# Perceiver kernel: self-attention weights loaded during cross attention, input copies dropped, two layer norms folded into the attention stages

## The chip, the cores and the metric

One core of one Trainium2 chip runs the whole program. Five engines work side by side on their own instruction streams: TensorE (PE; its weight loads are shown as PEld), VectorE (DVE), ScalarE (ACT), GpSimd (POOL) and SyncE (SP), which here only issues transfers. They meet through semaphores. The metric is device time in microseconds (us) for one execution, and less is better.

## The reference

Two layers act on x of 32 sequences x 64 positions x 256 features. Each step is `x = x + f(layernorm(x))`. The kernel fuses six such steps: attention over a context, a gated delta net, a mixture of experts, cross attention with biases, causal self-attention, and a quantised feed-forward. The change touches the last three:

```
x = x + _L1_xattn_ref(_layernorm(x), ctx, ctx, side, ..., pad_mask, side2d, Wq, bq, ..., Wo, bo)
x = x + _L1_attn_ref(_layernorm(x), Q, K, V, O)
x = x + _L1_ffn_ref(_layernorm(x), w_gate, w_up, w_down)

_layernorm:    m = mean(x); v = var(x); (x - m) / sqrt(v + 1e-5)
_L1_attn_ref:  q, k, v = Q x, K x, V x             # 16 heads of 64 features
               scores = q k^T, causal mask; attn = softmax(scores); out = O (attn v)
_L1_ffn_ref:   the three weight matrices are first rounded to 4 bits in blocks of 32
```

All data are float32.

## The kernel before, in words

The activations stay on the chip as X, 16 tiles of 128 rows (two sequences of 64 positions each) by 256 features. The program is a row of stages. Each stage is a block of its own: the engines meet at a barrier when it ends, and its tiles are freed.

The stages around the change, in order, are these.

- `stage_cross_attention` (names `ca_`, written out without loops). It walks 32 half tiles n, two for each tile t. SyncE feeds it: for each n it loads pad row and keys (`keys(n)`), then the values of n - 2 (`vals`). TensorE makes scores, turns probabilities over, multiplies them with the values. VectorE adds the biases and row minima (L1873), copies half of the turned probabilities (L1880) and adds the result to X (`update`, L1909).
- `stage_ln` (L83 to L93). VectorE takes statistics of 16 tiles (`bn_stats`), merges them (`bn_aggr`), ScalarE takes the root, VectorE the reciprocal. Nothing else runs.
- `stage_feature_major` (`fm`). Each tile is normalised by VectorE, turned over by TensorE and copied by ScalarE into `xnT`.
- `stage_self_attention` (names `sa_`). It works in 8 units u of two tiles (i = 2u and 2u + 1; t = 0, 1 in the unit). Each unit needs 20 projections: 8 for q, 8 for k, 4 for v. Those for unit u + 1 are spread over unit u as filler (`FILL`, `project`): 5, 5 and 3 while t = 0, then 1, 2 and 4. Even ones leave the PSUM bank by ScalarE, odd ones by VectorE (`leave`), so TensorE can't begin the next odd one before VectorE has copied the last. TensorE read its input from `xu`, a copy of a piece of `xnT` that VectorE makes at the start of a unit (`stage_x`, L2147). For a tile, VectorE masks and subtracts the maxima (`less_maxima`, L2157 to L2163), ScalarE takes the exponential, VectorE normalises (L2167 to L2171), TensorE turns the probabilities (L2045), multiplies with the values (L2068) and with `wo` (L2076), and VectorE adds the outcome to X (L2194). At t = 1 the scores (L2029, 64 + 64 small instructions) are directly followed by the product with the values (another 64 + 64). Units 0 to 5 run in a hardware loop (`Fori`), two units an iteration; units 6 and 7 are written out.
- SyncE loads the four weight matrices (1 MB each) at the start of self-attention, and TensorE waits for all of them. Behind them it loads the feed-forward weights `w_ffn`.
- Eight quantise jobs for those weights (`ffn_quantise_jobs`) run on VectorE during units 6 and 7. A half of the weights takes four: find the scales (three instructions, from L2245), multiply (L2250), round (L2251), multiply (L2252).
- `stage_ffn_weights` (`fw`) turns the quantised weights over, `stage_ln` and `stage_feature_major` follow once more, then `stage_ffn`.

Of the kernel before, what the change touches and what calls it, by code (L numbers as in the profile page):

```python
# [6 lines left out]
ALU = mybir.AluOpType  # L7
# [8 lines left out]
P = 128  # L16
# [3 lines left out]
DC = D // P  # L20
# [1550 lines left out]
def stage_cross_attention(nc, X, xnT, consts, a, kT_scr, v_scr):  # L1571

    with ExitStack() as ctx:
# [31 lines left out]
        oT = s.sb("oT", [P, DC, 2, S])  # L1605
        ps = s.ps("ps", [P, 8, 512])
        VALUE, SIDE = 6, 7
        names = ("w_in wo_in q_made q_ready qm_ready bvb_ready bvo_made bo_ready bo_added pad_ready amb_ready s_made lg_ready exp_ready "
                 "pT_madeA pT_madeD pT_keptA pT_keptD pv_made rinv_ready rT_made rT_ready rw_ready r_made r_ready oe_ready oT_ready wo_made x_ready").split()
        m = {n: s.sem(n) for n in names}  # L1610
        kT_in, v_in, pm_in = ([s.sem(f"{n}{p}") for p in range(2)] for n in ("kT_in", "v_in", "pm_in"))
        block = ctx.enter_context(nc.Block())

        @block.sync
        def _(sp):
# [26 lines left out]
            for n in range(2, NP + 2):  # L1642
                if n < NP:
                    keys(n)
                vals(n - 2)

# [106 lines left out]
        def _(act):  # L1753
# [45 lines left out]
            scales(NT - 1)  # L1799

# [52 lines left out]
        def _(dve):  # L1853
            dve.wait_ge(m["w_in"], 64)
# [49 lines left out]
            def update(t):  # L1904
# [4 lines left out]
                nc.vector.tensor_tensor(X[:, t, :], ps[:, SIDE, 0:D], X[:, t, :], ALU.add).then_inc(m["x_ready"], 1)  # L1909

# [28 lines left out]
            update(NT - 1)  # L1939


def stage_self_attention(nc, X, xnT, consts, a, w_ffn):
# [4 lines left out]
    with ExitStack() as ctx:  # L1947
# [6 lines left out]
        wq = s.sb("wq", [P, DC, H * DH])  # L1954
        wk = s.sb("wk", [P, DC, H * DH])
        wv = s.sb("wv", [P, DC, H * DH])
        wo = s.sb("wo", [P, HC, D])
        xu = s.sb("xu", [P, 2, DC, UT])
# [6 lines left out]
        mx = s.sb("mx", [P, H])  # L1965
        pT = s.sb("pT", [P, HC, P])
        zT = s.sb("zT", [P, HC, P])
        ps = s.ps("ps", [P, 8, 512])
        names = ("w_in dve_step spacer xu_ready projA_made projA_used projD_made projD_used s_made s_used max_sub exp_ready prob_ready "
                 "pT_made pT_ready z_made zA_ready zD_ready o_made o_used v_ready").split()  # L1970
# [14 lines left out]
        def _(sp):  # L1985
            for dst, src in ((wq, "sa_QT"), (wk, "sa_KT"), (wv, "sa_VT")):
                sp.dma_start(dst[:], a[src].rearrange("(c p) f -> p c f", p=P)).then_inc(m["w_in"], 16)
            sp.dma_start(wo[:], a["sa_OT"].rearrange("(c p) d -> p c d", p=P)).then_inc(m["w_in"], 16)

# [8 lines left out]
            with sp.Fori(0, NU // 2) as g:  # L1998
                for p in range(2):
                    swap(g * 2 + p, p)  # L2000
# [643 lines left out]
```

## Time and profile before

| | us |
|---|---|
| median of 3 runs (lowest, highest) | 1978.06 (1973.38, 1980.46) |
| the profiled execution: its own time | 1974.85 |
| its span from first to last instruction | 1973.0 |
| PE, PEld, DVE, ACT, POOL busy | 1468.8, 1016.4, 1059.1, 640.0, 397.4 |
| cross attention | 1066.5 to 1285 |
| layer norm and feature-major stage behind it | 1285 to 1307 |
| self-attention | 1307 to 1668 |
| weight stage, layer norm, feature-major | 1668 to 1698 |

A timeline row reads: start, duration, engine, line, operation, output<-input, shape, count, and in brackets how long the engine was idle before it and what ended the idle time. Several equal instructions are merged into one row. "<-issue" means that the profile shows nothing the engine waited for. TensorE takes a float32 product in two passes, so 2 products of the program show as 4 matmuls and 4 weight loads. PEclk is the granted TensorE clock as a share of 2.4 GHz.

### The profile page before, as it was taken

Reading aid. Unit: us, or ns where it says so; the run is one execution under the profiler, and the core shown is the slowest. Engines: PE = TensorE matmul, PEld = TensorE weight load, DVE = VectorE, ACT = ScalarE, POOL = GpSimd, SP = SyncE. Lnnn points to the kernel's source line nnn. Section 1 sums busy time; section 2 is a strip of 40 time slices with the busy share of each in tenths; the row PEclk is TensorE's granted clock in tenths of the full one; section 3 lists DMA queues with packets and bytes.
Section 4 is the critical chain, followed back from the end, with each engine's and each line's share of the span. In section 5 each row is a group of like instructions: output and inputs, shape, how many; then the busy total and the mean of one; then the engine's idle time right before and its main releaser. Section 6 shows DMA issues by size and latency. Waiting matters only on the chain. (4 is left out here: it accounts for less than half of the span.)

```text
span 1973.0 us, 33765 instructions
## 1 busy us (share of the span) xinstructions
PE 1468.8 (74%) x12983; PEld 1016.4 (52%) x12983; DVE 1059.1 (54%) x2288; ACT 640.0 (32%) x1316; POOL 397.4 (20%) x522
## 2 busy tenths in 40 slices
PE   5668988988649443899994999947899986594027
PEld 2345856757427333566662777626667765241003
DVE  4458569296570447111113888734554565545971
ACT  2252443434302110112112888712222222235340
POOL 0025217053040002233422455400000000002400
PEclk9879688697667555899995999958999999697559
DMA  8404222123202040134413233230111000000001
GB/s 307 159 0 107 67 44 97 34 54 119 44 15 94 31 149 11 49 98 131 132 18 100 85 90 92 69 133 22 23 40 24 21 22 22 1 0 0 0 0 43
DMA packets 126885, 125.60 MB, mean 64 GB/s; under 512 B 46225, under 2 KB 108065, under 8 KB 125730
## 3 DMA queue, kind: packets, MB, share of 16 engines
q1 hardware_dynamic: 100194, 91.28, 15.7%
q10 hardware_dynamic: 20416, 24.12, 3.6%
q0 software_dynamic: 6144, 8.39, 2.3%
q8 instruction: 89, 1.46, 0.3%
q14 instruction: 42, 0.34, 0.1%
HBM read 83.92 MB, written 31.46 MB: 58 GB/s over the span
## 5 line engine op out<-in xcount | busy, mean ns | idle before, releaser
L2412 POOL TENSOR_SCALAR ff_u<-ff_u 128x2048 f32<-128x2048 f32 x6 | 34.5, 5749 | 553.9 <-ACT ff_u L2385 553.9
L1761 ACT ACTIVATE ca_prob<-ca_lg,ca_mn 128x256 f32<-128x256 f32 x256 | 127.4, 500 | 27.6 <-DVE ca_mn L1873 26.8
L1448 PE MATMUL ex_ps_h<-ex_xiT,moe_w 128*128 128x512 f32 x256 | 113.7, 603 | 1.3 <-DVE ex_xiT L1492 1.3
L1459 PE MATMUL ex_ps_y<-moe_w,ex_hT 128*128 128x256 f32 x512 | 112.4, 380 | 0.9 <-ACT ex_hT L1480 0.9
L1459 PEld LDWEIGHTS ex_ps_y<-moe_w,ex_hT 128*128 128x128 f32 x512 | 96.6, 190 | 15.9 <-issue 2.9
L1480 ACT ACTIVATE ex_hT<-ex_ps_h,moe_b 128x512 f32<-128x512 f32 x64 | 44.0, 687 | 175.7 <-PE ex_ps_h L1448 175.7
L1873 DVE CUSTOM_DVE_ANT_0 ca_lg<-ca_ps,ca_amb 128x256 f32<-128x256 f32 x256 | 93.0, 415 | 8.8 <-PE ca_ps L1665 8.0
L2349 PE MATMUL ff_ps<-main_xnT,main_ffn_wT 128*128 x192 | 84.3, 602 | 6.1 <-DVE main_xnT L2449 6.1
L2339 PE MATMUL ff_ps<-main_consts,ff_col 128*1 128x128 f32 x5 | 1.8, 352 | 115.1 <-DVE ff_col L2425 115.1
L2016 PE MATMUL sa_ps<-sa_xu,sa_wq 128*128 128x256 f32 x256 | 63.9, 406 | 29.8 <-DVE sa_xu L2147 14.8
L1422 POOL DMA_INDIRECT moe_out_scr<-ex_yg,moe_idx_tab x32 | 50.4, 1575 | 162.3 <-DVE ex_yg L1510 157.4
L1675 PE MATMUL ca_ps<-main_consts,ca_prob 128*128 128x128 f32 x512 | 73.1, 282 | 12.2 <-DVE ca_pT L1880 6.6
L1448 PEld LDWEIGHTS ex_ps_h<-ex_xiT,moe_w 128*128 128x128 f32 x256 | 49.5, 194 | 61.0 <-issue 58.9
L642 PE MATMUL dn_ps<-dn_wv,dn_ctxT 128*128 128x256 f32 x256 | 61.0, 394 | 26.4 <-DVE main_x L1031 26.4
L1675 PEld LDWEIGHTS ca_ps<-main_consts,ca_prob 128*128 128x128 f32 x512 | 56.1, 142 | 34.3 <-ACT ca_pT L1768 17.2
L642 PEld LDWEIGHTS dn_ps<-dn_wv,dn_ctxT 128*128 128x128 f32 x256 | 50.6, 198 | 41.5 <-issue 34.8
L2016 PEld LDWEIGHTS sa_ps<-sa_xu,sa_wq 128*128 128x128 f32 x256 | 50.8, 204 | 40.4 <-issue 16.0
L632 PE MATMUL dn_ps<-dn_ctxT,dn_wk 128*128 128x512 f32 x128 | 68.2, 682 | 4.0 <-ACT dn_kT L744 4.0
L2016 PE MATMUL sa_ps<-sa_xu,sa_wk 128*128 128x256 f32 x256 | 62.9, 385 | 8.7 <-ACT sa_k L2097 7.8
L399 DVE TENSOR_TENSOR dn_Ti<-dn_Ti,dn_prod 128x150 f32<-128x150 f32 (+15 forms) x144 | 65.9, 458 | 4.9
L1510 DVE SCALAR_TENSOR_TENSOR ex_yg<-ex_ps_y,moe_gate_tab,ex_gb 128x256 f32<-128x256 f32 x32 | 14.0, 479 | 101.4 <-PE ex_ps_y L1459 101.4
L396 DVE TENSOR_TENSOR dn_prod<-dn_Lg,dn_Ti 128x150 f32<-128x150 f32 (+15 forms) x144 | 65.4, 454 | 4.9
(355 smaller groups left out, 3394.3 us busy)
## 6 DMA issues: line engine op xcount, KB each, us to landing
moe_w<-in_L_ffn_W_dram SPq DMA_DIRECT2D x16, 1024.0 KB, 8.1
xa_ctxT<-in_ctxT_dram SPq DMA_DIRECT2D x32, 256.0 KB, 4.8
xa_ctxN<-in_ctx_dram SPq DMA_DIRECT2D x16, 512.0 KB, 6.5
kT_scr<-dn_kT ACTq DMA_DIRECT2D x16, 512.0 KB, 4.2
v_scr<-dn_v ACTq DMA_DIRECT2D x16, 512.0 KB, 4.9
ca_kT<-kT_scr SPq DMA_DIRECT2D x32, 256.0 KB, 2.7
ca_v<-v_scr SPq DMA_DIRECT2D x32, 256.0 KB, 2.7
sa_vs<-sa_v SPq DMA_DIRECT2D x16, 512.0 KB, 5.3
```

What stands on the lines that cost most here:

```text
L396: step.done(eng.tensor_tensor(made, Lg[:, slot, j, j + 1:].unsqueeze(1).to_broadcast(shape), Ti[:, slot, c0:last, j:j + 1].to_broadcast(sh ...
L399: step.done(eng.tensor_tensor(rest, rest, made, ALU.subtract))
L632: mm = nc.tensor.matmul(ps[:, 4 + f, :], wk[:, c, f * P:(f + 1) * P], ctxT[:, i % 2, c], start=(c == 0), stop=(c == DC - 1))
L642: mm = nc.tensor.matmul(ps[:, 6 + b, k * D:(k + 1) * D], ctxT[:, i % 2, c, b, k * P:(k + 1) * P], wv[:, c, :], start=(c == 0), stop=(c == ...
L1422: pool.indirect_dma_start(out_scr, bass.IndirectOffsetOnAxis(ap=idx_tab[:, e, c:c + 1], axis=0), yg[:, e % 2, c, :], None, compute_op=ALU. ...
L1448: mm = nc.tensor.matmul(ps_h[:, k % 4, :], w1[:, p, f, k * P:(k + 1) * P], xiT[:, p, f, :], start=(f == 0), stop=(f == DC - 1))
L1459: mm = nc.tensor.matmul(ps_y[:, c // 2, (c % 2) * D:(c % 2 + 1) * D], hT[:, k, c * P:(c + 1) * P], w2[:, p, k, :], start=(k == 0), stop=(k ...
L1675: mm = nc.tensor.transpose(ps[:, 4 + k % 2, (j * 2 + c) * P:(j * 2 + c + 1) * P], prob[:, n % 2, 2 * k + j, c * P:(c + 1) * P], ident)
L1761: nc.scalar.activation(prob[:, n % 2, j], lg[:, n % 2, j], ACT.Exp, bias=mn[:, n % 2, j:j + 1], scale=-1.0, accum_out=sums[:, n // 2 % 2, ...
L1873: nc.vector.tensor_tensor_reduce(lg[:, n % 2, j], ps[:, j % 4, j // 4 * S2:(j // 4 + 1) * S2], amb[:, n % 2], 1.0, 3e38, ALU.add, ALU.min, ...
L2016: mm = nc.tensor.matmul(bank[:, 0:UT], w[:, c, f * P:(f + 1) * P], xu[:, p, c, :], start=(c == 0), stop=(c == DC - 1))
L2349: mm = nc.tensor.matmul(ps[:, n % 4, :], wT[:, c, n * P:(n + 1) * P], xnT[:, c, bass.ds(g * GT, GT)], start=(c == 0), stop=(c == DC - 1))
```

## The change

Cross attention gets `ahead`, four tiles for the self-attention weights, and SyncE issues their loads when n = 8, between the values of n = 6 and the pad row of n = 9. TensorE's wait for them in self-attention is gone: the end of cross attention stands behind them. Both attention stages take the statistics of a tile right behind its update, with a wait of VectorE for its own update, and do the merging, root and reciprocal at their end; the two `stage_ln` are gone. `xu` is gone, and TensorE reads `xnT`. The loop of self-attention is written out. The eight jobs now run one each behind the statistics of tiles 4 to 11.

```
-def stage_cross_attention(nc, X, xnT, consts, a, kT_scr, v_scr):
+def stage_cross_attention(nc, X, mean_rstd, xnT, consts, a, kT_scr, v_scr, ahead):
@@ cross attention, SyncE
                 vals(n - 2)
+                if n == 8:
+                    attention_weights(sp, a, ahead, sa_in)
+            sp.wait_ge(sa_in, 64)
@@ cross attention, ScalarE (self-attention: the same three lines)
             scales(NT - 1)
+            act.wait_ge(m["ln_eps_ready"], 1)
+            act.wait_ge(m["var_ready"], NT)
+            nc.scalar.activation(mean_rstd[:, :, 1], mean_rstd[:, :, 1], ACT.Sqrt, bias=ln_eps[:]).then_inc(m["rstd_ready"], 1)
@@ cross attention, VectorE
                 nc.vector.tensor_tensor(X[:, t, :], ps[:, SIDE, 0:D], X[:, t, :], ALU.add).then_inc(m["x_ready"], 1)
+                dve.wait_ge(m["x_ready"], t + 1)
+                nc.vector.bn_stats(stats[:, t, :], X[:, t, :]).then_inc(m["stats_made"], 1)
...
             update(NT - 1)
+            dve.wait_ge(m["stats_made"], NT)
+            for i in range(NT):
+                nc.vector.bn_aggr(mean_rstd[:, i, :], stats[:, i, :]).then_inc(m["var_ready"], 1)
+            dve.wait_ge(m["rstd_ready"], 1)
+            nc.vector.reciprocal(mean_rstd[:, :, 1], mean_rstd[:, :, 1])
+def attention_weights(sp, a, ahead, sem):
+    for name, src in (("wq", "sa_QT"), ("wk", "sa_KT"), ("wv", "sa_VT"), ("wo", "sa_OT")):
+        sp.dma_start(ahead[name][:], a[src].rearrange("(c p) f -> p c f", p=P)).then_inc(sem, 16)
@@ self-attention, TensorE
-            pe.wait_ge(m["w_in"], 64)
-                    if n == 0:
-                        pe.wait_ge(m["xu_ready"], u + 1)
-                            mm = nc.tensor.matmul(bank[:, 0:UT], w[:, c, f * P:(f + 1) * P], xu[:, p, c, :], start=(c == 0), stop=(c == DC - 1))
+                            mm = nc.tensor.matmul(bank[:, 0:UT], w[:, c, f * P:(f + 1) * P], xnT[:, c, u * UT:(u + 1) * UT], start=(c == 0), stop=(c == DC - 1))
-            with pe.Fori(0, NU // 2 - 1) as g:
-                attend(g * 2, 0, True)
-                attend(g * 2 + 1, 1, True)
-            attend(NU - 2, 0, True)
-            attend(NU - 1, 1, False)
+            for u in range(NU):
+                attend(u, u % 2, u + 1 < NU)
@@ self-attention, VectorE (the tile ends with)
+            def next_job(i):
+                if i >= 4 and jobs:
+                    if i == 4:
+                        dve.wait_ge(w_ffn_in, 48)
                     jobs.pop(0)()
...
                     nc.vector.tensor_tensor(X[:, i, :], ps[:, 4, 0:D], X[:, i, :], ALU.add).then_inc(m["o_used"], 1)
-                    next_job(unrolled)
+                    dve.wait_ge(m["o_used"], i + 2)
+                    nc.vector.bn_stats(stats[:, i, :], X[:, i, :]).then_inc(m["stats_made"], 1)
+                    next_job(i)
```

SyncE's order in cross attention, before, around n = 8 (`ca_pm` is the pad row, `ca_kT` the keys, `ca_v` the values):

```order
L1627 DMA ca_kT<-kT_scr 128x512
L1633 DMA ca_v<-v_scr 128x512
L1624 DMA ca_pm<-in_pad_dram 128x256
L1627 DMA ca_kT<-kT_scr 128x512
L1633 DMA ca_v<-v_scr 128x512
```

and after:

```order
L1630 DMA ca_kT<-kT_scr 128x512
L1636 DMA ca_v<-v_scr 128x512
L1962 DMA ahead_wq<-in_sa_QT_dram 128x2x1024
L1962 DMA ahead_wk<-in_sa_KT_dram 128x2x1024
L1962 DMA ahead_wv<-in_sa_VT_dram 128x2x1024
L1962 DMA ahead_wo<-in_sa_OT_dram 128x8x256
L1627 DMA ca_pm<-in_pad_dram 128x256
L1630 DMA ca_kT<-kT_scr 128x512
L1636 DMA ca_v<-v_scr 128x512
```

Four loads of 1 MB each now stand between the values of n = 6 and the pad row, keys and values that follow.

VectorE's order in self-attention, before, from the end of tile 11 to tile 12's first job (the first written-out unit; `sa_q`, `sa_k` copies are the odd projections):

```order
L2194 TENSOR_TENSOR main_x<-sa_ps,main_x 128x256
L2201 REGISTER_ALU
L2201 COMPARE_AND_BRANCH
L2147 TENSOR_SCALAR sa_xu<-main_xnT 128x512
L2097 COPY sa_q<-sa_ps 128x256 x2
L2245 TENSOR_REDUCE sa_w_scale<-main_w_ffn 128x72
L2246 TENSOR_SCALAR sa_w_scale<-sa_w_scale 128x72
L2247 RECIPROCAL sa_w_inv<-sa_w_scale 128x72
L2097 COPY sa_q<-sa_ps 128x256 x2
```

and after, from the end of tile 4 to the copies behind tile 5:

```order
L2200 TENSOR_TENSOR main_x<-sa_ps,main_x 128x256
L2202 BN_STATS sa_stats<-main_x 128x6
L2253 TENSOR_REDUCE sa_w_scale<-main_w_ffn 128x72
L2254 TENSOR_SCALAR sa_w_scale<-sa_w_scale 128x72
L2255 RECIPROCAL sa_w_inv<-sa_w_scale 128x72
L2106 COPY sa_k<-sa_ps 128x256 x2
...
L2200 TENSOR_TENSOR main_x<-sa_ps,main_x 128x256
L2202 BN_STATS sa_stats<-main_x 128x6
L2258 TENSOR_TENSOR main_w_ffn<-main_w_ffn,sa_w_inv 128x2304
L2106 COPY sa_q<-sa_ps 128x256 x4
```

Each job now stands directly ahead of the copies that free TensorE's odd bank, and the copy into `xu` is gone. TensorE's own order of products is unchanged.

## Rows read from the trace of the kernel before

**Rows 1.** time of a stretch (its us; busy us of PE, PEld, DVE, ACT, POOL; PEclk; DMA share; GB/s).
```profile
1353.00:1638.00 285.00, 260.64 (x2688) 201.13 (x2688) 153.46 (x193) 69.80 (x112) 0.00 (x0) 0.99 0.11 24
```

**Rows 2.** timeline at the start of self-attention (start, us, engine, line, operation, [idle before <-releaser]).
```profile
1307.92 0.38 SPq L1987 DMA_DIRECT2D sa_wq<-in_sa_QT_dram  x1
1320.76 9.25 PE L2016 MATMUL sa_ps<-sa_xu,sa_wq 128*128 128x256 f32 x32 [14.09 <-DMA sa_wo<-in_sa_OT_dram]
```

**Rows 3.** timeline, VectorE, end of cross attention and the layer norm behind it.
```profile
1284.90 0.42 DVE L1909 TENSOR_TENSOR main_x<-ca_ps,main_x 128x256 f32<-128x256 f32 x1 [1.66 <-PE ca_ps L1697]
1286.61 5.33 DVE L83 BATCH_NORM_STATS2 ln_stats<-main_x  x16 [0.25 <-issue]
1291.98 1.17 DVE L86 BATCH_NORM_AGGREGATE main_mean_rstd<-ln_stats 128x2 f32<-128x6 f32 x16
1293.53 0.25 DVE L88 RECIPROCAL main_mean_rstd<-main_mean_rstd 128x16 f32<-128x16 f32 x1 [0.38 <-ACT main_mean_rstd L93]
```

**Rows 4.** timeline, cross attention: VectorE's copy behind an update; then SyncE and TensorE.
```profile
1206.60 0.69 DVE L1880 COPY ca_pT<-ca_ps 128x512 f32<-128x512 f32 x1 [0.46 <-PE ca_ps L1675]
...
1116.71 0.32 SPq L1633 DMA_DIRECT2D ca_v<-v_scr  x1
1131.47 1.15 PE L1665 MATMUL ca_ps<-ca_kT,ca_qm 32*128 32x256 f32 x16
```

**Rows 5.** timeline, TensorE: first projections during units 0 and 3; then the waits of 1353 to 1638.
```profile
1353.06 7.57 PE L2016 MATMUL sa_ps<-sa_xu,sa_wq 128*128 128x256 f32 x20 [8.18 <-DVE sa_xu L2147]
1478.36 4.58 PE L2016 MATMUL sa_ps<-sa_xu,sa_wq 128*128 128x256 f32 x20 [1.03 <-DVE sa_xu L2147]
...
PE sa_ps L2016 <- DVE sa_xu L2147: 14.8, 7, 8.2
```

**Rows 6.** timeline: VectorE's update and TensorE's scores, tile 6 and tile 12; then a job.
```profile
1499.17 0.42 DVE L2194 TENSOR_TENSOR main_x<-sa_ps,main_x 128x256 f32 x1 [1.75 <-PE sa_ps L2076]
1503.10 1.16 PE L2029 MATMUL sa_ps<-sa_k,sa_q 64*64 64x64 f32 x64 [0.56 <-DVE sa_k L2097]
...
1618.83 0.42 DVE L2194 TENSOR_TENSOR main_x<-sa_ps,main_x 128x256 f32<-128x256 f32 x1 [1.64 <-PE sa_ps L2076]
1624.16 1.16 PE L2029 MATMUL sa_ps<-sa_k,sa_q 64*64 64x64 f32 x64 [0.80 <-DVE sa_k L2097]
...
1601.13 2.54 DVE L2245 TENSOR_REDUCE sa_w_scale<-main_w_ffn 128x72 f32<-128x2304 f32 x1
1603.94 0.60 DVE L2247 RECIPROCAL sa_w_inv<-sa_w_scale 128x72 f32<-128x72 f32 x1
```

**Rows 7.** timeline, the last two tiles of self-attention.
```profile
1639.56 1.16 PE L2029 MATMUL sa_ps<-sa_k,sa_q 64*64 64x64 f32 x64
1644.37 1.22 DVE L2157 TENSOR_TENSOR sa_lg<-sa_ps,main_consts 128x1024 f32<-128x1024 f32 x1
1649.51 5.26 PE L2076 MATMUL sa_ps<-sa_wo,sa_zT 128*128 128x256 f32 x16 [4.98 <-DVE sa_zT L2189]
...
1665.28 2.55 DVE L2252 TENSOR_TENSOR main_w_ffn<-main_w_ffn,sa_w_scale 128x2304 f32<-128x2304 f32 x1
```

**Rows 8.** timeline, the end of the weight stage, and the first row behind the second layer norm.
```profile
1673.92 2.14 ACT L2291 COPY main_ffn_wdT<-fw_ps 128x128 f32<-128x128 f32 x12
1685.56 0.78 DVE L1557 TENSOR_SCALAR fm_xn<-main_x,main_mean_rstd 128x256 f32 x2 [1.24 <-DVEq L1552]
```

**Rows 9.** timeline, TensorE: the three waits put down to issue.
```profile
1384.48 0.27 PE L2068 MATMUL sa_ps<-sa_pT,sa_vs 64*64 64x64 f32 x2 [1.47 <-issue]
1425.54 0.21 PE L2068 MATMUL sa_ps<-sa_pT,sa_vs 64*64 64x64 f32 x1 [1.81 <-issue]
1642.43 0.24 PE L2068 MATMUL sa_ps<-sa_pT,sa_v 64*64 64x64 f32 x1 [1.71 <-issue]
```

**Rows 10.** DMA queues from 1376 to 1437 us, then from 1437 to 1596 us.
```profile
q8 instruction: 5, 0.08, 0.6%
...
q1 hardware_dynamic: 655, 4.32, 12.0%
```

More of the change, by code:

```diff
@@ L1953, in stage_self_attention @@
         ident = consts[:, C_IDENT]
[L1954 to L1958, printed above, removed]
+        wq, wk, wv, wo = (ahead[n] for n in ("wq", "wk", "wv", "wo"))
         q = s.sb("q", [P, 2, HC, UT])
@@ L2132, in _ @@
             exponentials(0)
-            with act.Fori(0, NU // 2 - 1) as g:
-                attend(g * 2, 0, True)
-                attend(g * 2 + 1, 1, True)
-            attend(NU - 2, 0, True)
-            attend(NU - 1, 1, False)
+            for u in range(NU):
+                attend(u, u % 2, u + 1 < NU)
+            act.wait_ge(m["ln_eps_ready"], 1)
+            act.wait_ge(m["var_ready"], NT)
+            nc.scalar.activation(mean_rstd[:, :, 1], mean_rstd[:, :, 1], ACT.Sqrt, bias=ln_eps[:]).then_inc(m["rstd_ready"], 1)
         @block.vector
         def _(dve):
+            nc.vector.memset(ln_eps[:], LN_EPS).then_inc(m["ln_eps_ready"], 1)
             dve.sem_inc(m["projD_used"], 1)
@@ L2144, in _ @@
             K = 3
-            def stage_x(u, p):
-                nc.vector.tensor_scalar(xu[:, p], xnT[:, :, bass.ds(u * UT, UT)], 1.0, None, ALU.mult).then_inc(m["xu_ready"], 1)
             jobs = ffn_quantise_jobs(nc, dve, w_ffn, w_scale, w_inv, w_ffn_done)
-            def next_job(unrolled):
-                if unrolled and jobs:
+            def next_job(i):
+                if i >= 4 and jobs:
+                    if i == 4:
+                        dve.wait_ge(w_ffn_in, 48)
                     jobs.pop(0)()
@@ L2179, in fill @@
                             leave(dve, nc.vector.tensor_copy, u + 1, 1 - p, FILL[t][n], FILL[t][n + 1], 1)
-                    if more and t == 0:
-                        stage_x(u + 1, 1 - p)
                     fill(0)
-                    next_job(unrolled)
                     fill(1)
@@ L2200, in _ @@
             normalise(0)
-            with dve.Fori(0, NU // 2 - 1) as g:
-                attend(g * 2, 0, True)
-                attend(g * 2 + 1, 1, True)
-            dve.wait_ge(w_ffn_in, 48)
-            attend(NU - 2, 0, True, unrolled=True)
-            attend(NU - 1, 1, False, unrolled=True)
-            assert not jobs
+            for u in range(NU):
+                attend(u, u % 2, u + 1 < NU)
+            assert not jobs
+            dve.wait_ge(m["stats_made"], NT)
+            for i in range(NT):
+                nc.vector.bn_aggr(mean_rstd[:, i, :], stats[:, i, :]).then_inc(m["var_ready"], 1)
+            dve.wait_ge(m["rstd_ready"], 1)
+            nc.vector.reciprocal(mean_rstd[:, :, 1], mean_rstd[:, :, 1])
 FFN_BLK = 32
@@ L2524, in build_program @@
         stage_feature_major(nc, X, mean_rstd, consts, xnT, "fm3")
-        stage_cross_attention(nc, X, xnT, consts, a, kT_scr, v_scr)
-        stage_ln(nc, X, mean_rstd, "ln4")
-        stage_feature_major(nc, X, mean_rstd, consts, xnT, "fm4")
         w_ffn = s.sb("w_ffn", [P, FFN_COLS])
-        stage_self_attention(nc, X, xnT, consts, a, w_ffn)
+        with ExitStack() as inner:
+            t = Scope(nc, inner, "ahead")
+            ahead = {n: t.sb(n, shape) for n, shape in (("wq", [P, DC, 1024]), ("wk", [P, DC, 1024]), ("wv", [P, DC, 1024]), ("wo", [P, 8, D]))}
+            stage_cross_attention(nc, X, mean_rstd, xnT, consts, a, kT_scr, v_scr, ahead)
+            stage_feature_major(nc, X, mean_rstd, consts, xnT, "fm4")
+            stage_self_attention(nc, X, mean_rstd, xnT, consts, a, w_ffn, ahead)
         wT = s.sb("ffn_wT", [P, DC, 12 * P])
```

29 lines of the change are left out of this document (14 added, 15 removed).

## Prediction

> **What bounds the kernel now.** I read the timeline stage by stage, then who waits for whom inside each stage, because the shares of busy time are averages over a dozen stages. The change touches only what lies between 1066 and 1698 us of the span.
>
> In self-attention TensorE sets the pace: from 1353 to 1638 us it is busy 260.64 of 285 us, at a granted clock of 0.99, while VectorE is busy 153.46 [rows 1]. So in there whatever keeps TensorE waiting is paid in full, and work on VectorE costs something only where TensorE waits for it. Between the attention stages the opposite holds. A layer norm runs with nothing beside it, so all its time is on the path. And at the start of self-attention TensorE sits idle for the weights [rows 2].
>
> **The change part by part.** The sum is made against the profiled execution, 1974.85 us (its span is 1973.0).
>
> *Weights.* The first of the four loads is issued at 1307.92, and TensorE starts at 1320.76, released by the last of them [rows 2]. With the weights in place TensorE can start when the block opens. SyncE's first issue at 1307.92 shows when that is, and I allow 0.4 us for VectorE's and ScalarE's opening increments. 1320.76 - 1308.3 = 12.4 us saved. The bounds are 11.5 and 12.8.
>
> *What those loads disturb.* In cross attention they follow the load of values issued at 1116.71 [rows 4]. They took 12.84 us from first issue to last landing at the start of self-attention [rows 2]. Here that gives 1117.0 + 12.8 = 1129.9. The pad row, keys and values for n = 9 queue behind them, and the keys are 256 KB, which at the same rate is 0.8 us more: 1130.7. TensorE wants these keys at 1131.47 [rows 4]. So they fit with 0.8 us to spare, which is thin. POOL waits for the pad row with the next tile's bias and scale spreading behind it, and needs some 1.5 us for the row, so it may be late by about a microsecond too. I take +0.7, with bounds 0 and +4.
>
> *First layer norm.* Before, the last update of X starts at 1284.90 and the reciprocal ends at 1293.53 + 0.25 = 1293.78: 8.88 us [rows 3]. After, behind the update (0.42) stands one `bn_stats`, 5.33 / 16 = 0.33 and some 0.1 for its own wait, and then the merge to the reciprocal as before, 1293.78 - 1291.98 = 1.80 [rows 3]. That is 2.7, so 6.2 saved. ScalarE's table for the root is loaded ahead of the wait, as before. Barrier and start of the next stage are the same.
>
> *Statistics inside the stages.* In cross attention VectorE idles 0.46 us behind each update, until TensorE has the next turned probabilities ready [rows 4]. The statistics of 0.4 us fit in. Only in the last tile is there no such gap. I take +0.3 for 16 tiles; the bounds are 0 and 16 x 0.4 = 6.4. In self-attention, behind an even tile, the next VectorE copy starts 0.75 us after the update starts (1499.17, 1499.92) [rows 6]. Update and statistics take 0.8: nothing.
>
> *Input copy.* TensorE waits 14.8 us in all, 7 times, for `xu` [rows 5]. One is 8.18 us in unit 0, since the copy for unit 1 stands behind the first tile's softmax. The other six are 6.6 us. In unit 0, TensorE can now do the first two projections at once, the third when ScalarE has made its exponential, and has only the fourth and fifth to do when VectorE is through at about 1353. Before, the five took 7.57 us there, against 4.58 for the same five later [rows 5]: the clock had fallen during the wait. Three of five projections earlier is 4.58 x 3 / 5 = 2.7 us if the clock falls all the same, and 5.7 if it doesn't. I take 4.0. The other six waits give back 6.6.
>
> *Jobs.* They move from tiles 12 to 15 to tiles 4 to 11, one a tile, each between the statistics and the copies that free TensorE's odd bank. There TensorE does get held up. The model is tile 12: with a job of 2.55 us behind the update (the multiplication, as in [rows 7]) and a short one hidden behind the next copy, scores start 1624.16 - 1618.83 = 5.33 us after the update, against 3.93 without a job (1503.10 - 1499.17) [rows 6]. That is 1.4 late, and TensorE's whole queue with it. With the statistics ahead, 0.37 more.
> - Tiles 4 and 8: finding the scales takes 1603.94 + 0.60 - 1601.13 = 3.41 us [rows 6]. 1.4 + (3.41 - 2.55) + 0.37 = 2.6 late, twice: 5.3.
> - Tiles 6 and 10: rounding. It is the lighter operation over the same elements; by the same rule, if it took between 1.3 and 2.55, 0.5 to 1.8. I take 0.6, twice: 1.2.
> - Tiles 5, 7, 9, 11: a multiplication. TensorE now has three projections before it needs the odd bank, 3 x 4.58 / 5 = 2.7 us. VectorE is ready after update, statistics, 2.55 and a copy, 3.8 us after an update that starts as TensorE's last product ends. So about 1.4 late, four times: 5.6.
> - Gone from tiles 12 and 13: the 1.4 above and what the scales job of tile 12 cost, which stood between copies, where TensorE had both banks to go on with: somewhere from 0 to its 3.41, I take 0.9 as nearer to nothing. -2.3.
>
> *The last two tiles.* The scores of tile 15 are there at 1639.56 + 1.16 = 1640.72, but VectorE takes them up at 1644.37, behind two jobs: 3.65 us [rows 7]. TensorE then waits 4.98 us and runs the sixteen products with `wo` in 5.26 us [rows 7]; at the pace of unit 3 sixteen take 4.58 x 16 / 20 = 3.7 [rows 5]. Without the jobs the wait is 1.3 us, and the clock should hold. 3.65 + 1.6 = 5.2; I take 5.0, with 3.6 as the lower bound. The job at 1665.28 ends the stage, at 1667.83; merging the statistics takes its place at the same length. 0.
>
> *Second layer norm.* ScalarE ends the weight stage at 1673.92 + 2.14 = 1676.06, and the first tile is normalised at 1685.56, of which 1.24 is the start of that stage [rows 8]. 9.50 - 1.24 = 8.2 saved.
>
> *The loop written out.* In the first passage of the loop TensorE stops in units 0 and 1 amid the product of tile 1 and tile 3 with their values, for 1.47 and 1.81 us, and nothing shows that it waited for; in the same lines of the second and third passage it doesn't [rows 9]. Five transfers of instructions fall in the time of the first passage, and from 1437 to 1596 the ordinary queue is the only one left [rows 10]. So code is fetched once for the loop and then kept, and a dense run of small instructions can outrun the fetching. Written out, the code of units 2 to 5 must be fetched too. In straight code there are four places with scores directly ahead of such a product (units 0, 1, 6 and the last unit's 1642.43), and three of them stopped, 1.66 us on average. Four new places x 3/4 x 1.77 (I take what the unit really lost) = +5.3. The bounds are -3.5 (the places shift with the instruction count, and the two stops of now can go as well) and +7.
> The Trainium skill ("Advanced Engine Details and Errata", ISA Cache) says that TensorE's instruction memory holds 128 KB in lines of 256 instructions; by that the loop body fitted in, and the written-out code is fetched line by line, as the trace's transfers show. It speaks against this part of the change.
>
> **The sum:** -12.4 + 0.7 - 6.2 + 0.3 - 4.0 - 6.6 + 5.3 + 1.2 + 5.6 - 2.3 - 5.0 - 8.2 + 5.3 = -26.3. 1974.85 - 26.3 = 1948.5. The median of the runs is 3.2 us above the profiled execution, so a median may come out near 1951; I say 1949.
>
> **The rivals.**
>
> *Less is lost in self-attention: about 1937.* The jobs hide better (TensorE's even bank gives it work), and code fetching stops it no more than now. For it: behind tile 12 two jobs cost 1.4 together [rows 6], 0.7 each, where I charge 1.5 for a job. Then the 12.1 of the eight jobs becomes 8 x 0.7 = 5.6, and 5.3 of code becomes 0: 1948.5 - 11.8 = 1937. Against it: one of those two jobs stood where TensorE had other work, and these don't.
>
> *The loads disturb cross attention: about 1960.* The keys, the pad row and the code of three engines must pass 4 MB on the same transfer engines, which they keep to themselves for most of the 12.8 us. If the keys come 4 us late, POOL and TensorE lose that and the pipeline needs a tile to recover, and if code fetches fall behind too, 5 more: 1958 to 1962. Against it: it is one window of 13 us in 218, and every other transfer wanted in it is small.
>
> *Slower than before: about 1990.* The clock. After 8.18 us of waiting, twenty matmuls cost 3.0 us more (7.57 against 4.58) [rows 5]. If each of 16 tiles had a pause long enough, by a job or a code fetch, that would be 16 x 3.0 = 48 us: 1948.5 + 48 less the 3 already seen = 1993. It turns slower from nine such falls on (26.3 / 3.0). Against it: pauses of 1.0 to 1.8 us stand in the loop now, and the clock is 0.99 over it [rows 1]; the longest new pause is 2.6.
>
> *The change doesn't do what it says.* The start of self-attention might be held by something else, the copy of `xnT` or the feed-forward loads. Then 12.4 falls away: 1961. Nothing in the rows speaks for it: the idle time ends with the weights' landing [rows 2].
>
> **How the numbers follow.** Forecast (1943 to 1955): 0.58. Less lost in self-attention (1931 to 1943): 0.22. Disturbed cross attention or start (1955 to 1967): 0.15. Slower: 0.03. Something else: 0.02. The bounds of the unknown costs are in total about -14 and +14, rarely together. For 8 in 10 I take 1936 to 1960. What this measurement can tell from no change is about 0.3%, 6 us: faster beyond that 0.96, within 0.01, slower 0.03.
>
> **What would show it.** TensorE's first product of self-attention within 0.6 us of the stage's first SyncE row, with no wait for a DMA. The keys' loads in cross attention behind the weights, with or without a wait of TensorE near the score of n = 9. From the last update of each attention stage to the reciprocal 2.7 us. TensorE's waits for VectorE's `sa_k` and `sa_q` copies up by some 10 us, worst behind tiles 4 and 8 (about 2.6), and 1.4 behind 5, 7, 9 and 11. Four or five waits put down to issue in self-attention at t = 1, where there were two. The prediction is wrong if self-attention, from its start to the last update less the weight wait, is shorter than before by more than 15 us or longer at all, or if cross attention grows by more than 4 us.

## The result, and the profile after

The changed kernel takes 1954.47 us (median of 4 runs, 1954.08 to 1955.38) against 1979.26 (4 runs, 1973.38 to 1981.89) for the kernel before: a ratio of 0.988, 95% interval 0.9868 to 0.9892. The forecast was 1949, with a range of 1936 to 1960. The profiled executions took 1955.38 and 1974.85, with spans of 1953.6 and 1973.0, so 19.4 of the 26.3 us of the sum are there.

These rows of the changed kernel bound its stages (timeline, columns as in the groups before):

```profile
1068.67 0.37 SPq L1619 DMA_DIRECT2D ca_wq<-in_L_xattn_WqT_dram  x1
...
1290.89 0.42 DVE L1919 TENSOR_TENSOR main_x<-ca_ps,main_x 128x256 f32<-128x256 f32 x1 [2.25 <-PE ca_ps L1703]
...
1309.37 0.40 SPq L2008 DMA_DIRECT2D main_w_ffn<-in_L_ffn_w_up_dram  x1
1309.44 1.22 PE L2028 MATMUL sa_ps<-main_xnT,ahead_wq 128*128 128x256 f32 x2 [1.31 <-ACTq L2115]
...
1651.80 0.43 DVE L2200 TENSOR_TENSOR main_x<-sa_ps,main_x 128x256 f32<-128x256 f32 x1 [3.88 <-PE sa_ps L2088]
...
1665.99 0.33 PE L1547 MATMUL fm_ps<-main_consts,fm_xn 128*128 128x128 f32 x1 [3.10 <-DVE fm_xn L1557]
```

TensorE starts self-attention 0.07 us behind the stage's first SyncE row; the 14.09 us wait for `sa_wo` [rows 2] is gone. Differences of such rows give a table, in us. The last six lines are experiments told below.

| kernel | up to ca | ca to its last update | to sa's first product | sa to its last update | to the first product of fm | rest |
|---|---|---|---|---|---|---|
| before | 1066.6 | 218.3 | 35.9 | 344.2 | 21.1 | 287.0 |
| after | 1068.7 | 222.2 | 18.6 | 342.4 | 14.2 | 287.6 |
| difference | +2.1 | +3.9 | -17.3 | -1.8 | -6.9 | +0.6 |
| sum of the prediction | 0 | +1.0 | -18.6 | -0.5 | -8.2 | 0 |
| written_out_only | 1068.2 | 219.6 | 35.7 | 345.5 | 21.0 | 287.0 |
| loads_only | 1070.1 | 221.4 | 23.9 | 344.1 | 22.0 | 287.2 |
| loads_spread | 1068.7 | 220.5 | 18.5 | 341.7 | 14.1 | 287.5 |
| table_early | 1069.6 | 222.3 | 17.2 | 342.2 | 12.5 | 287.3 |
| no_jobs | 1066.6 | 222.6 | 18.5 | 326.5 | 13.6 | 287.1 |
| jobs_between_v | 1065.2 | 222.9 | 18.5 | 328.3 | 14.3 | 287.6 |

Each row is one profiled execution. The first column differs by up to 5 us between kernels that are equal there. So single executions can't settle 2 us in the whole time. The column of self-attention is steadier: `after`, loads_spread and table_early, which are equal there, lie within 0.7 us.

Three places lose against the sum. **Cross attention** (timeline of the changed kernel behind the loads; SPq is SyncE's queue):

```profile
1122.73 4.55 SPq L1627 DMA_DIRECT2D ca_pm<-in_pad_dram  x1
1127.33 2.14 SPq L1630 DMA_DIRECT2D ca_kT<-kT_scr  x1
1136.60 1.15 PE L1671 MATMUL ca_ps<-ca_kT,ca_qm 32*128 32x256 f32 x16 [1.95 <-issue]
DMA to landing us min/median/max: 2.7/5.9/9.2
```

The pad row's issue takes 4.55 us behind the four big loads, the keys' 2.14, and the slowest keys of this stretch land 9.2 us after their issue (the last line, of the view of the tile `ca_kT`). The score of n = 9 follows 9.27 us behind the keys' issue, with 1.95 us in which TensorE waits for nothing that the profile names; the landing after 9.2 us falls in its last moment, so these keys are what it waited for. Tile 3 takes 14.82 us from update to update; before, 12.61.

**The ends of both attention stages** (timeline of ScalarE and VectorE, end of cross attention):

```profile
1291.81 1.17 DVE L1954 BATCH_NORM_AGGREGATE main_mean_rstd<-ca_stats 128x2 f32<-128x6 f32 x16
1293.06 1.28 ACT L1808 ACT_TABLE_LOAD   x1 [5.91 <-DVE main_mean_rstd L1954]
1294.35 0.31 ACT L1808 ACTIVATE main_mean_rstd<-main_mean_rstd,ca_ln_eps 128x16 f32<-128x16 f32 x1
1294.70 0.25 DVE L1956 RECIPROCAL main_mean_rstd<-main_mean_rstd 128x16 f32<-128x16 f32 x1 [1.72 <-ACT main_mean_rstd L1808]
```

ScalarE sits idle for 5.91 us and then loads the table for the root behind the wait, on the path. From the update (1290.89) to the reciprocal's end it is 4.06 us, where 2.7 was forecast. The end of self-attention shows the same 4.06.

**Self-attention** (all waits of TensorE from 1340 to 1625 us; us in total, times, longest; then two stretches, columns as in [rows 1]; then the tile behind the first job):

```profile
PE sa_ps L2028 <- ACT sa_k L2106: 9.0, 7, 1.3
PE sa_ps L2028 <- DVE sa_q L2106: 7.2, 5, 1.7
PE sa_ps L2041 <- DVE sa_k L2106: 5.0, 7, 0.7
PE sa_ps L2028 <- DVE sa_k L2106: 4.3, 2, 2.2
PE sa_ps L2080 <- issue: 3.7, 3, 1.6
...
1441.00:1464.00 23.00, 20.13 (x182) 14.34 (x181) 13.84 (x17) 4.37 (x6) 0.00 (x0) 0.85 0.09 19
1464.00:1485.00 21.00, 18.35 (x201) 15.62 (x200) 13.32 (x17) 5.57 (x10) 0.00 (x0) 1.00 0.14 32
...
1442.51 1.03 PE L2028 MATMUL sa_ps<-main_xnT,ahead_wk 128*128 128x256 f32 x4
1445.69 1.95 PE L2028 MATMUL sa_ps<-main_xnT,ahead_wk 128*128 128x256 f32 x4 [2.15 <-DVE sa_k L2106]
1448.36 1.94 PE L2041 MATMUL sa_ps<-sa_k,sa_q 64*64 64x64 f32 x61 [0.72 <-DVE sa_k L2106]
```

The 14.8 us for `sa_xu` [rows 5] are gone. Waits for `sa_q`, 7.2 us (before 0.8), and for `sa_k`, 4.3, stand in their place. Four of the five for `sa_q`, 1.36 us each, stand behind multiplications; the fifth, 1.7, is in the first unit and is there without jobs too. The two for `sa_k`, 2.15 us each, stand behind the jobs that find scales. Behind such a pause the granted clock falls from 2.4 GHz to 1.2 for a while (0.85 over the stretch, 1.00 in the next), and the same four products take 1.95 instead of 1.03. So the tile behind the first such job takes 23.01 us and that behind the second 21.77; one without a job and without a stop takes 17.98. In this stretch TensorE stops three times for nothing that the profile shows ("issue"), 3.7 us in all, where two such stops cost 3.3 before.

### The profile page after: what moved, and what is told of

Same layout as the page of the kernel before. It is cut to its first block and busy times, and to the rows that moved or that the text cites. A ratio compares the mean times of both kernels' runs of the same rounds, so it can differ in the third digit from the quotient of the medians.

```text
span 1953.6 us, 33288 instructions
## 1 busy us (share of the span) xinstructions
PE 1474.1 (75%) x12983; PEld 1022.0 (52%) x12983; DVE 1057.9 (54%) x2280; ACT 639.6 (33%) x1316; POOL 397.0 (20%) x522
## 3 DMA queue, kind: packets, MB, share of 16 engines
q1 hardware_dynamic: 100194, 91.28, 15.8%
q8 instruction: 101, 1.65, 0.4%
## 5 line engine op out<-in xcount | busy, mean ns | idle before, releaser
L1459 PEld LDWEIGHTS ex_ps_y<-moe_w,ex_hT 128*128 128x128 f32 x512 | 96.6, 190 | 15.8 <-issue 2.9
L2028 PE MATMUL sa_ps<-main_xnT,ahead_wk 128*128 128x256 f32 x256 | 64.5, 390 | 13.5 <-ACT sa_k L2106 9.0
L2028 PE MATMUL sa_ps<-main_xnT,ahead_wq 128*128 128x256 f32 x256 | 63.1, 399 | 11.8 <-DVE sa_q L2106 7.2
L1510 DVE SCALAR_TENSOR_TENSOR ex_yg<-ex_ps_y,moe_gate_tab,ex_gb 128x256 f32<-128x256 f32 x32 | 14.1, 480 | 101.4 <-PE ex_ps_y L1459 101.4
L2357 PEld LDWEIGHTS ff_ps<-main_xnT,main_ffn_wT 128*128 128x128 f32 x192 | 37.3, 195 | 53.0 <-issue 53.0
```

What stands on the lines that cost most here:

```text
L1459: mm = nc.tensor.matmul(ps_y[:, c // 2, (c % 2) * D:(c % 2 + 1) * D], hT[:, k, c * P:(c + 1) * P], w2[:, p, k, :], start=(k == 0), stop=(k ...
L2028: mm = nc.tensor.matmul(bank[:, 0:UT], w[:, c, f * P:(f + 1) * P], xnT[:, c, u * UT:(u + 1) * UT], start=(c == 0), stop=(c == DC - 1))
L2357: mm = nc.tensor.matmul(ps[:, n % 4, :], wT[:, c, n * P:(n + 1) * P], xnT[:, c, bass.ds(g * GT, GT)], start=(c == 0), stop=(c == DC - 1))
```

## The experiments

The medians are set beside runs of the kernel before on the same chip; where stages are compared, the profile's rows decide.

**table_early: is the table load a cost of both ends?**

```
             act.wait_ge(m["ln_eps_ready"], 1)
+            nc.scalar.activation(ln_eps[:, 1:2], ln_eps[:, 0:1], ACT.Sqrt)
             act.wait_ge(m["var_ready"], NT)
```

> The changed kernel, with a root of one element in front of ScalarE's wait for the variances, at the end of both attention stages. Theory: the table for the root is loaded behind that wait in the changed kernel (1293.06, 1.28 us, 5.91 idle before it) and stood on the path twice; now it is loaded ahead, the time from the last update to the reciprocal falls from 4.06 to about 2.7 us in both stages, and the kernel is 2.5 us faster (1952 against 1954.5). Rival: the load was hidden behind the sixteen aggregates anyway, or another is put in behind the wait; then nothing changes (0, within 0.5 us).

Measured: 1950.54 us (4 runs, 1944.3 to 1954.5), ratio 0.9859 (0.9825 to 0.9893). In the trace (end of cross attention):

```profile
1288.12 1.28 ACT L1807 ACT_TABLE_LOAD   x1
1289.42 0.20 ACT L1807 ACTIVATE ca_ln_eps<-ca_ln_eps 128x1 f32<-128x1 f32 x1
1294.02 0.31 ACT L1809 ACTIVATE main_mean_rstd<-main_mean_rstd,ca_ln_eps 128x16 f32<-128x16 f32 x1 [4.40 <-DVE main_mean_rstd L1955]
1294.36 0.25 DVE L1957 RECIPROCAL main_mean_rstd<-main_mean_rstd 128x16 f32<-128x16 f32 x1 [0.38 <-ACT main_mean_rstd L1809]
```

The load runs while VectorE still works; update (1291.90) to reciprocal's end is 2.71 us. The first product of the stage behind comes 1.37 us earlier at one end and 1.34 at the other. The theory holds: 2.7 us. The Trainium skill ("ScalarE: Activation LUTs", What ACT_TABLE_LOAD costs) charges a switch of tables with about 1.28 us and a further 1.38 for draining. The 1.28 is this row's; of the second part nothing was on the path here, since taking the load off it gave 1.37 and not 2.66.

**no_jobs and jobs_at_end: what do the jobs cost where they stand?**

```
 no_jobs:       the jobs aren't run (the feed-forward weights stay unquantised)
 jobs_at_end:   -                if i >= 4 and jobs:
                +                if i >= 12 and jobs:        # and a second call behind fill(0), as before the change
```

> The changed kernel without the eight quantising jobs: the feed-forward weights stay unquantised, all else is as it was. It prices the jobs where they stand. Theory: 17 us, so 1937.5, each pair of tiles of self-attention takes 39.3 to 39.5 us, and the pauses of 2.15 us with the low clock behind them are gone. Rival, the prediction's sum: 12.1, so 1942.4.

> The changed kernel, with the eight quantising jobs back in tiles 12 to 15, two a tile, as before the change. Theory from the two traces: tiles 4 to 11 lose 5.2 + 4.0 (find the scales), 4 x 1.6 (multiply) and some 1.8 (one rounding) = 17 us to the jobs, and tiles 12 to 15 pay about 7 for having them: 10 us faster than the changed kernel, 1944.5. Rival, the prediction's own sum: the eight jobs cost 12.1 in tiles 4 to 11 and the last tiles save 7.3, so 4.8 us faster, 1949.7. Granted clock between tiles 4 and 5 back at 1.0 by the theory.

Measured: no_jobs 1938.39 us (ratio 0.9813, 0.9771 to 0.9854), self-attention 326.5 against 342.4. So the jobs cost 15.8 us, near the theory's 17, and not the 12.1 of the prediction. By tiles: 5.0 and 3.8 behind the two that find scales, 1.62 behind each of four multiplications (21.95 against 20.33), 0.6 and 0.4 behind the roundings.

jobs_at_end: 1953.30 us (ratio 0.9878, 0.9851 to 0.9904), 1 us faster than the changed kernel where 10 were expected. That expectation fell. Two of TensorE's waits from 1340 to 1625 us:

```profile
PE sa_ps L2080 <- issue: 8.3, 5, 1.9
PE sa_ps L2028 <- DVE sa_k L2106: 1.3, 1, 1.3
```

Two things ate the gain. In the last four tiles the jobs cost 8.4 us (68.6 against 60.2 without jobs), and the last one another 2.6 ahead of the aggregates, which now wait for it (16.8 us from the last update to fm's first product, against 14.2): 11 instead of the 7 that I had. And there are more stops put down to issue. Five with 8.3 us are listed, but one of them (1.7) is the wait of the last unit, told below with pad220, which the changed kernel has too, behind the end of its stretch. Without it the stops are four with 6.7 us against three with 3.7, though TensorE's program is the same. Behind one of them, 1.70 us long, the granted clock also falls, and tile 3 takes 21.42 us against 19.45 in no_jobs. Why there are more of them stays open: a pause for a job may give the code time to arrive, but in no_jobs, with no job in the way, the stop of the third unit is missing as well. Jobs at the end are no better than jobs in the middle.

**jobs_between_v: the same jobs in VectorE's idle time**

At t = 1 VectorE copies two v banks, and TensorE needs some 3.4 us for each. One job goes between the two copies, a short step ahead of them.

```
-                    next_job(i)                                   # behind the statistics of tile i
+                        if more and (t, n) == (1, 2):
+                            if u in before_v: before_v[u]()       # scale step or rounding
+                            leave(dve, nc.vector.tensor_copy, u + 1, 1 - p, 16, 18, 1)
+                            if u in between_v: between_v[u]()     # maxima or multiplication
+                            leave(dve, nc.vector.tensor_copy, u + 1, 1 - p, 18, NCH, 1)
```

> The changed kernel, with the eight quantising jobs moved into VectorE's idle time at t = 1: each job of 2.54 us behind the first of VectorE's two v copies (a gap of 2.74 us before the second), the roundings (1.34) and the short scale steps (0.8) ahead of the first (a gap of 2.13), over units 0 to 5. Theory: what a job costs is set by the slot behind it, not by its length: behind an update it holds q and k copies that TensorE waits for (1.6 to 5 us each, 15.8 in all against a kernel without jobs), between the v copies nothing. Self-attention then takes what it takes without jobs, 326.5 to 328 us against 342.4, and the kernel is 14 to 16 us faster than the changed one: 1939. Rival: VectorE's work is a loss wherever it stands (its copies, scores and sums chain from tile to tile), then a good part of the 12 us of the prediction's term stays and the time is 1948 or above.

Measured: 1940.24 us (ratio 0.9815, 0.9796 to 0.9834), 14 us faster. Timeline of VectorE, then two of TensorE's waits:

```profile
1411.32 0.69 DVE L2109 COPY sa_v<-sa_ps 128x512 f32<-128x512 f32 x1 [1.34 <-PE sa_ps L2031]
1412.16 2.56 DVE L2265 TENSOR_TENSOR main_w_ffn<-main_w_ffn,sa_w_inv 128x2304 f32<-128x2304 f32 x1
1414.76 0.69 DVE L2109 COPY sa_v<-sa_ps 128x512 f32<-128x512 f32 x1
...
PE sa_ps L2080 <- issue: 7.2, 5, 1.7
PE sa_ps L2041 <- DVE sa_k L2106: 5.0, 7, 0.7
```

The job of 2.56 us fills the gap between the copies, and no wait for `sa_q` is among the waits. Self-attention takes 328.3 us, 1.7 more than without any job, and one more stop accounts for 1.5 of these (the five in the list hold the last unit's wait, as above). So the slot sets a job's price, not its length.

**written_out_only: what does the written-out code cost?**

```
-            with pe.Fori(0, NU // 2 - 1) as g:                # on every engine; nothing else is changed
+            for u in range(NU):
+                attend(u, u % 2, u + 1 < NU)
```

> The kernel before, with the loops over units of self-attention written out on every engine and nothing else changed (the input copies, the weights' loads, the separate layer norms and the jobs in the last tiles stay). It prices the fetching of code alone. Theory from the two traces: three exposed stops where there were two, +0.4 to +1.5 us, 1975 to 1976.5 against a profiled 1974.85. Rival, the prediction's term: +5.3, 1980. Second rival: a gain of up to 3.5, as the written-out code waits for no register, 1971.5.

Measured: 1978.16 us (10 runs), ratio 1.0003 (0.9988 to 1.0018). Self-attention is 1.3 us longer (345.5), with three stops (4.4 us) instead of two (3.3). Behind the third, 1.88 us long, the granted clock falls, and tile 5 takes 21.61 us instead of 17.80. Tiles at t = 0 take 21.51 instead of 21.69 to 21.98, and the first update comes 1.0 us earlier, which together give most of it back. The prediction's +5.3 falls. The +1.3 itself is not more than what one stop does, and kernels with the same TensorE program differ by one stop (2.4 us in loads_spread, 3.7 in the changed kernel, 4.3 in table_early).

**loads_only and loads_spread: the weights during cross attention**

```
 loads_only:    the kernel before, with attention_weights(...) at n == 8 and without the wait in self-attention
 loads_spread:  -                if n == 8:
                -                    attention_weights(sp, a, ahead, sa_in)
                +                if n >= 8 and n % 2 == 0 and n < 24:       # one piece of 512 KB each
                +                    attention_weights(sp, a, ahead, sa_in, (n - 8) // 2)
```

> The kernel before with the self-attention weights loaded during cross attention at the same place as in the changed kernel, and nothing else changed. Theory: of the 3.9 us that cross attention is longer in the changed kernel (222.2 against 218.3 from its first SyncE row to the last update) the 4 MB of loads in one go cost 3 and the layer norm's statistics 1; so cross attention 221.3 here, the weight wait of 12.4 gone, 1969 or 9 us faster than before. Rival, the prediction's two terms: loads 0.7, statistics 0.3, the rest chance: cross attention 219, 11.7 us faster, 1966.5.

> The changed kernel, with the same 4 MB loaded in eight pieces of 512 KB, one for each second n from 8 to 22, instead of four loads of 1 MB in a row at n = 8. Theory: the burst fills the queue (one issue took 4.55 us) and keys, pad row and code come late behind it; a piece of 512 KB does not, so cross attention is back at 219 to 219.5 us and the kernel 3 us faster than the changed one, 1951.5. Rival: the 3.9 us come from the statistics on VectorE in every tile; then cross attention stays at 222.2 and the time at 1954.5.

Measured: loads_only 1968.05 us (10 runs), ratio 0.9953 (0.9935 to 0.9971). The wait's removal gives 12.0 (35.9 to 23.9), and cross attention is 3.0 longer. Tile 3 takes 14.89 us from update to update, as in the changed kernel without any statistics, so the loads do that. loads_spread: 1950.17 us (ratio 0.9855, 0.9834 to 0.9876). Tile 3 takes 12.47, and the wait at the score is gone:

```profile
1135.11 1.15 PE L1671 MATMUL ca_ps<-ca_kT,ca_qm 32*128 32x256 f32 x16
```

The burst costs 2.3 us and the pieces nothing. In the first fifteen tiles the statistics show no cost. The last tile takes 7.96 us here, but without statistics it takes 7.09 (before), 7.40 (loads_only) or 7.73 (written_out_only), so what they cost there isn't settled. The rest of the 3.9 us is the way to the first update (39.2 to 41.1 us over all kernels here), which no edit explains. The 3 us of the theory were 2.3 and chance.

**all_three**

The three edits together. 

> The changed kernel with the three edits together: a root of one element ahead of ScalarE's wait at both ends, the loads in eight pieces, and the jobs between the v copies. Theory: they stand in different places, so their gains add: 2.7 + 3 + 15 = 20.7, 1933.8, which is 2.3% below the kernel before. Rival: the gains overlap or one of them is not there (jobs 6 instead of 15, or loads 0): 1939 to 1943.

Measured: 1935.62 us (1933.7 to 1939.3), ratio 0.9791 (0.977 to 0.9813). By the stages the gains add: 219.7, 17.2 and 328.7 for the three columns up to self-attention; the next one, 13.4, is 0.9 above table_early's. What is left in self-attention without a named cause is the stops.

**pad48, pad96, pad220, pad_split: what are the stops put down to issue?**

From 1340 to 1625 us of the changed kernel the queue for instructions moves this (packets, MB, share):

```profile
q8 instruction: 21, 0.34, 0.5%
```

That is 21 transfers of 16 KB. The stretch holds about seven units, and in the built program one unit is 780 instructions of TensorE (768 matmuls and weight loads in the trace), so a transfer brings some 7 x 780 / 21 = 260 of them, an estimate. Counted in the trace of jobs_between_v from the first score at t = 1, a stop came behind 218, 206, 194 and 182 matmuls and weight loads in units 0, 1, 2 and 3. That moves by 12 a unit, and 780 is 3 x 256 + 12, so transfers of 256 instructions fit. The experiment shifts the code:

```
+            for _ in range(48):                # 96, 220; pad_split: 28 here and 20 in the first unit
+                pe.sem_inc(apart, 1)           # TensorE, behind its last product of cross attention
```

> The kernel with the three edits together, with 48 semaphore instructions more on TensorE behind its last product of cross attention (where it waits for the layer norm), so that everything behind stands 48 instructions further on in the code. In the written-out code one unit of self-attention is 780 instructions of TensorE and its code comes in transfers of 256, so the place where a new transfer begins moves 12 instructions a unit; the stops put down to issue lie in the 128 short products of the values at t = 1, at some 94, 82, 70 and 58 instructions into scores and values together less 128, and are gone from the fifth unit on. Theory: the stop comes from that place alone, so with 48 more the first unit stands where the fifth stood: no stop of 1.4 to 1.7 us in the first three or four units, 5 to 6 us faster (1930), if the last units, whose place then lies in the scores, don't stop either. Rival: the stops come from the first passes over something else (other transfers, the start of the stage); then they stay at t = 1 of the first four units and the time is unchanged, 1935.5.

> The same with 96 semaphore instructions. Theory: the place lies in the scores of t = 1 in all units, behind a wait of TensorE, and in the middle of the scores at t = 0 a place of the same kind costs nothing now: no stops, 1929 to 1931. Rival: as for 48, the stops stay; or they come back at another place.

> The same with 220 semaphore instructions, which is 256 less 36: the place lies 36 instructions further back, and all seven units stand where the first four stood or ahead of it. Theory: seven stops at t = 1 instead of five, 1.5 us each, so 3 us slower than the kernel with the three edits (1938.5), the instructions themselves apart, if these last longer than TensorE's wait at the end of cross attention. Rival: five stops in the same units, 1935.5.

> The kernel with the three edits and 48 semaphore instructions on TensorE, but 28 of them behind its last product of cross attention and 20 in the first unit of self-attention, ahead of the third product of the next unit's queries, where TensorE waits 3.29 us for ScalarE's copy. By the starts of the three kernels before it (self-attention 2.83, 10.07 and 29.2 us later with 48, 96 and 220) one of them takes 0.15 us, and 4.5 us of them are hidden at the first place: 28 take 4.3 and 20 take 3.1, so both are hidden. Theory: self-attention starts as early as with no such instruction (17.2 us behind the last update), its stops at t = 1 are gone as with 48, and the time is 2.8 us below that kernel's 1931.2: 1928.4, about 2.5% below the kernel before. Rival: the 20 delay the first unit by what they last (3 us), as the products that go on behind the wait are issued late; then 1931.

| kernel | median us | ratio (95%) | to sa's first product | sa |
|---|---|---|---|---|
| all_three | 1935.62 | 0.9791 (0.977 to 0.9813) | 17.2 | 328.7 |
| pad48 | 1931.23 | 0.9764 (0.9746 to 0.9782) | 20.0 | 322.6 |
| pad96 | 1936.25 | 0.979 (0.9771 to 0.9808) | 27.3 | 323.3 |
| pad220 | 1964.10 | 0.9928 (0.9907 to 0.9948) | 46.4 | 328.1 |
| pad_split | 1929.11 | 0.9758 (0.9735 to 0.9781) | 17.2 | 322.3 |

TensorE's waits put down to issue over the same seven units, all_three first, then pad48 (both 1340 to 1625 us), then pad220 (1370 to 1655 us):

```profile
PE sa_ps L2084 <- issue: 7.5, 5, 1.6
```

```profile
PE sa_ps L2087 <- issue: 1.6, 1, 1.6
```

```profile
PE sa_ps L2087 <- issue: 7.2, 7, 1.8
```

Five stops become one with 48 and seven with 220. The one that is left is of another kind. It stands in the last unit, ahead of the first product with the values, and the changed kernel has it too (timeline, and from the view of the tile `sa_vs` the time to landing):

```profile
1627.29 1.10 SPq L2013 DMA_DIRECT2D sa_vs<-sa_v  x2
DMA to landing us min/median/max: 4.4/5.3/6.3
1634.48 0.24 PE L2080 MATMUL sa_ps<-sa_pT,sa_v 64*64 64x64 f32 x1 [1.74 <-issue]
```

TensorE's program waits there for the copy of the values into `vs`. The second of the two copies is issued at 1627.8 and lands 6.3 us later, 0.3 us before the product. In the other units projections fill this time; the last unit has none. The wait is 1.6 to 1.75 us in all fourteen kernels, with and without padding, so it doesn't hang on the place in the code. The third stop of [rows 9] is this one too.

So the stops of the code are four in all_three (5.8 us), none with 48 and six with 220 (one of its seven places has none). The theory holds in that where a new transfer begins decides whether TensorE can stop. Two sizes missed. The six stops with 220 are of 0.5 to 1.4 us, 0.9 on average, and not 1.5, so self-attention with 220 isn't slower than with none. The further on the place lies, the shorter is the stop: 1.65 us behind 182 matmuls and weight loads, 1.21 behind 218 (all_three), 0.51 behind 254 (pad220). Behind 170 and fewer there is none in the written-out code (the later units of all_three, every unit of pad48). And a semaphore instruction takes 0.15 us, by the differences of the starts (7.2 us for 48 more), so all but some 30 stand on the path: pad96 gives back what it gains, and pad220's median is 28 us above all_three's. With 28 and 20 in two waits of TensorE they cost nothing (17.2), and pad_split is the fastest kernel here, 2.4% below the one before. It ran on another occasion than all_three, so of the 6.5 us between their medians the stage's 6.4 (328.7 to 322.3) are what the trace bears out. The next column moves with the padding as well, from 13.4 to 12.5, 11.0, 12.4 and 11.0 us; no run separates why.

The Trainium skill says that crossing from one 16 KB block to the next is "mostly hidden", as the sequencer fetches the next while the current one runs ("Runtime: NRT & Kernel Launch", Instruction fetch mechanics). For most crossings of this stage the trace agrees: of some 21, four have a stop in all_three. But where the crossing falls late among 128 matmuls and weight loads of scores and 128 of products, which run in little over 2 us, it isn't so: 1.2 to 1.65 us each in the first four units. It also says there that "Branching breaks sequential prefetch" and that kernels "prefer full unrolling"; written_out_only shows no gain from it.

## Why the prediction was right, and where its steps missed

The time lay in the range, 5.5 us above the forecast, within the forecast's own case. But the sum was 6.9 us too good, and several terms were off in both directions: the jobs by 3.7 us, the table by 2.7 and the loads by 1.6 one way, the code by some 4 to 5 the other. That the total came so near is in part luck.

- **Weights, -12.4:** right; loads_only shows -12.0.
- **Disturbance of cross attention, +0.7:** the place was named (score of n = 9), the size wasn't: 2.3 for the burst. The issue of the pad row was held 4.55 us, which the sum had not charged. With what no edit explains the stage grew by 3.9, just inside the 4 that was named as the sign of being wrong.
- **Statistics in cross attention, +0.3:** none in fifteen tiles; from 0 to 0.9 in the last, not settled.
- **Layer norms, -6.2 and -8.2:** the step that failed is "ScalarE's table for the root is loaded ahead of the wait, as before". It is loaded behind it, 1.3 to 1.4 us each time. Without that the layer norms gave what was said: 23.9 to 17.2 is -6.7, and 21.1 to 12.5 is -8.6.
- **First wait for `xu`, -4.0:** 2.6 (55.26 to 52.63, loads_only to after), just under its lower bound of 2.7. **The others, -6.6:** about right; without the copy a tile at t = 0 went from 21.51 (written_out_only) to 20.33, so 7.1 for six. Counted from the loop's 21.69 it is 8.2.
- **Jobs, +12.1:** mis-sized, 15.8. Multiplications 1.62 where 1.4 was said. The scales 5.0 and 3.8 where 2.6 was said: the pause (2.15) was right, but the clock that falls behind it had been kept for a rival. That rival (nine falls and more, 1990) didn't come; two falls did.
- **End of the jobs, -2.3 and -5.0:** right; tile 14 went from 16.81 to 11.70, tile 13 from 19.17 to 17.98.
- **Fetching of code, +5.3:** mis-sized. Stops went from 3.3 to 3.7 us, one more of them and not two or three; written_out_only shows +1.3 in the stage. The step behind it was "three of them stopped" out of four places: the third, 1642.43 [rows 9], was the wait for `vs` and no fetch. And the places aren't alike: where a transfer begins moves by 12 instructions a unit, and in the later units it is too early in scores and products for a stop. This error hid those of the jobs and the table.
- **Elsewhere, 0:** +2.1 ahead of the changed stages and +0.6 behind, chance by the first column of the table.

Of the rivals, "less is lost in self-attention" had one half right (the code) and one wrong (the jobs), and "the loads disturb cross attention" came at about half its price.

## What to carry to other kernels

Ask of a piece of work that is moved into a busy stage not how long it is but what is queued behind it: 15.8 us of cost went to 1.7, one code stop of 1.5 included, once the jobs stood between and ahead of two copies that their producer needs 3.4 us for. When a merged stage ends in a wait, look whether something that needs no data (a table load) now stands behind it, and put a dummy instruction ahead. Split a large load ahead of time into pieces that the running stage's own loads can stand behind; here 512 KB at a time did it, the only size tried. And before a stop put down to issue is called a fetch of code, look for a transfer that lands just before its end.

## What the runs showed of the hardware

- The stops "<-issue" in written-out code depend on where the 16 KB transfers begin: 48 instructions of padding took all four away, worth 6 us. What else decides them is open: with the same TensorE program and the same jobs they were 2.4, 3.7 and 4.3 us (loads_spread, the changed kernel, table_early), and with other places for the jobs 4.0, 5.5 and 6.7 (no_jobs, jobs_between_v, jobs_at_end).
- A semaphore instruction on TensorE took 0.15 us.
- In the changed kernel both pauses of 2.15 us were followed by a fall of the granted clock (0.85 and 0.92 over the tile), while the pauses of 1.36 us behind multiplications left it at 1.00. In the first unit, behind a wait of 3.28 us, it is 0.86 from 1338 to 1362 us. Stops of 1.70 us (jobs_at_end) and 1.88 us (written_out_only) were followed by a fall to 1.2 GHz as well, 0.92 over the tile each time, while one of 1.92 us in table_early was not, 1.00 over the 20 us behind it. Which pauses bring a fall isn't settled by these rows.
